# Causal mask of the row maxima moved from VectorE to TensorE, with coarser steps in the order of work

## The edit

In the max steps the mask of the diagonal block is no longer added by VectorE. TensorE adds it to the PSUM slot, with one matmul of 128 columns for each of the two heads (identity times mask, bf16), and VectorE takes the plain maximum. The tile "edge" is gone. In ORDER, the four dependent operations of "peak" become one step, where those of the first head pair stood between max steps of the second. The statistics ("stat", "moments") and the normalised tiles ("xn") of the next sequence were spread over many steps of two units, and stand now in one block at k == 9 of one unit. The step "out", ScalarE's copy of the sums of the first 512 queries, stood behind values(n, 3) at k == 5 and stands now behind the scores of k == 6, ahead of values(n, 4).

```diff
@@ -140,26 +140,6 @@
 
         return [("max", u, e, t, i) for t in range(TB) for i in range(t * P // CHUNK + 1)]
 
-    def peak(u, e):
-
-        return [("peak", u, e, i) for i in range(4)]
-
-    def both_maxima(u):
-
-        late = maxima(u, 1)
-        out = maxima(u, 0) + late[:1]
-        for i, step in enumerate(peak(u, 0)):
-            out += [step] + late[i + 1:i + 2]
-        return out + late[5:] + peak(u, 1)
-
-    def moments(b):
-
-        return [("stat", b, t) for t in range(TB)] + [("moments", b)]
-
-    def xn_tiles(b):
-
-        return [("xn", b, t) for t in range(TB)]
-
     def scores(u, k):
 
         return [("scores", u, k, x) for x in range(parts(k))]
@@ -185,9 +165,9 @@
             out += [("tokens", 0, x), ("qkv", 0, x), ("spread", 0, x)]
         out += [("norm", 0)] + stacks(0, 0) + stacks(0, 1)
         main = [("qkv", 1, 0), ("spread", 1, 0), ("qkv", 1, 1), ("spread", 1, 1), ("norm", 1)]
-        out += spread(main, maxima(0, 0), len(main)) + peak(0, 0)
+        out += spread(main, maxima(0, 0), len(main)) + [("peak", 0, 0)]
         main = [("neg", 0, 0)] + stacks(1, 0)
-        return out + spread(main, maxima(0, 1), len(main)) + peak(0, 1) + stacks(1, 1) + [("neg", 0, 1)]
+        return out + spread(main, maxima(0, 1), len(main)) + [("peak", 0, 1)] + stacks(1, 1) + [("neg", 0, 1)]
 
     def period(n):
 
@@ -205,20 +185,18 @@
                 main += [("norm", n + 2)]
             if k == 1 and n:
                 main += [("back", n - 1, 1)]
+            if k == TILES + 2:
+                main += [("out", n, 0)]
             if k == TILES + 4:
                 main += [("back", n, 0)]
             if k >= 2:
                 main += [("values", n, k - 2)]
-            if k == TILES + 1:
-                main += [("out", n, 0)]
             if g == 0 and b and k in (5, 7):
                 main += [("turn", b - 1, (k - 5) // 2)]
             if g == 0 and b and k in (6, 8):
                 main += [("project", b - 1, (k - 6) // 2, i) for i in range(2)]
-            if g == 0 and b + 1 < B and k > 1:
-                main += moments(b + 1)[k - 2:k - 1]
-            if g == 1 and b + 1 < B and k < 4:
-                main += xn_tiles(b + 1)[2 * k:2 * k + 2]
+            if g == 0 and b + 1 < B and k == 9:
+                main += [("moments", b + 1), ("xn", b + 1)]
             if g == 1 and b + 1 < B and k in (6, 7):
                 main += [("tokens", b + 1, k - 6)]
             if g == 1 and k == 8:
@@ -227,13 +205,13 @@
         main += stacks(n + 2, 0) + [("values", n, NS - 2)] + stacks(n + 2, 1) + [("values", n, NS - 1), ("out", n, 1)]
         if not more:
             return main
-        fill = both_maxima(n + 1)
+        fill = maxima(n + 1, 0) + [("peak", n + 1, 0)] + maxima(n + 1, 1) + [("peak", n + 1, 1)]
         out = spread(main, fill, end)
-        at = out.index(("peak", n + 1, 0, 3))
+        at = out.index(("peak", n + 1, 0))
         later = [i for i, s in enumerate(out) if i > at and s[0] == "scores"][2]
         return out[:later] + [("neg", n + 1, 0)] + out[later:] + [("neg", n + 1, 1)]
 
-    ORDER = moments(0) + xn_tiles(0) + first()
+    ORDER = [("moments", 0), ("xn", 0)] + first()
     for n in range(UNITS):
         ORDER += period(n)
     ORDER += [("back", UNITS - 1, 1)]
@@ -281,7 +259,6 @@
         kT = sb("kT", [P, 3, PAIRS, L], F32R)
         mxp = sb("mxp", [P, TB, HG, CHUNKS])
         mx = sb("mx", [P, TB, HG])
-        edge = sb("edge", [P, CHUNK])
         neglo = sb("neglo", [P, TB, HG])
         prob = sb("prob", [P, PROBS, HG, QC])
         oT = sb("oT", [P, 2, QC])
@@ -393,10 +370,6 @@
             @block.gpsimd
             def _(pool):
                 set_constants(pool, c)
-                pool.memset(edge[:], 0.0)
-                pool.drain()
-                pool.affine_select(out=edge[:, CHUNK - P:], in_=edge[:, CHUNK - P:], compare_op=ALU.is_ge, fill=-1e30,
-                                   base=0, pattern=[[-1, P]], channel_multiplier=1)
 
                 def root(b):
 
@@ -459,14 +432,12 @@
 
                 for step in ORDER:
                     what = step[0]
-                    if what == "stat":
-
-                        b, t = step[1:]
-                        if t == 0:
-                            dve.wait_ge(s_x[b], 16)
-                        v.bn_stats(stats[:, t, :], tile(b, t))
-                    elif what == "moments":
-
+                    if what == "moments":
+
+                        b = step[1]
+                        dve.wait_ge(s_x[b], 16)
+                        for t in range(TB):
+                            v.bn_stats(stats[:, t, :], tile(b, t))
                         dve.drain()
                         for t in range(TB):
                             v.bn_aggr(mv[:, t, :], stats[:, t, :])
@@ -474,8 +445,8 @@
                         v.tensor_scalar(vpe[:], mv[:, :, 1], LN_EPS, None, ALU.add).then_inc(s_var, 1)
                     elif what == "xn":
 
-                        b, t = step[1:]
-                        if (b, t) == (0, 0):
+                        b = step[1]
+                        if b == 0:
 
                             dve.wait_ge(s_w, WLOADS)
                             dve.wait_ge(s_init, 1)
@@ -490,9 +461,10 @@
                         dve.wait_ge(s_rstd, b + 1)
                         if b:
                             copied(dve, ("tokens", b - 1, 1))
-                        last = v.tensor_scalar(xn[:, t, :], tile(b, t), mv[:, t, 0:1], rstd[:, t:t + 1], ALU.subtract, ALU.mult)
-                        if t == TB - 1:
-                            last.then_inc(s_xn, 1)
+                        for t in range(TB):
+                            last = v.tensor_scalar(xn[:, t, :], tile(b, t), mv[:, t, 0:1], rstd[:, t:t + 1],
+                                                   ALU.subtract, ALU.mult)
+                        last.then_inc(s_xn, 1)
                     elif what == "spread":
 
                         u, x = step[1:]
@@ -512,29 +484,23 @@
                         n = min(CHUNK, (t + 1) * P - i * CHUNK)
                         dve.wait_ge(s_deep, DEEP_AT[step] + 2)
                         for h in range(2):
-                            got = dslot(step, h)[:, 0:n]
-                            peak = mxp[:, t, 2 * e + h, i:i + 1]
-                            if i * CHUNK + n == (t + 1) * P:
-                                v.tensor_tensor_reduce(got, got, edge[:, CHUNK - n:], 1.0, LOWEST, ALU.add, ALU.max,
-                                                       peak).then_inc(s_dve, 1)
-                            else:
-                                v.tensor_reduce(peak, got, AX_X, ALU.max).then_inc(s_dve, 1)
+                            v.tensor_reduce(mxp[:, t, 2 * e + h, i:i + 1], dslot(step, h)[:, 0:n], AX_X, ALU.max
+                                            ).then_inc(s_dve, 1)
                     elif what == "peak":
 
-                        u, e, i = step[1:]
+                        u, e = step[1:]
                         pair = mxp[:, :, 2 * e:2 * e + 2, :]
                         mine = mx[:, :, 2 * e:2 * e + 2]
                         rest = neglo[:, :, 2 * e:2 * e + 2]
                         st = qs[:, u % 2].rearrange("p t (h n) -> p t h n", n=KC)[:, :, 2 * e:2 * e + 2, :]
                         dve.drain()
-                        if i == 0:
-                            v.tensor_tensor(mine, pair[:, :, :, 0], pair[:, :, :, 1], ALU.max)
-                        elif i == 1:
-                            v.tensor_scalar(st[:, :, :, 3 * DH].bitcast(F32R), mine, -1.0, None, ALU.mult)
-                        elif i == 2:
-                            v.tensor_tensor(rest, st[:, :, :, 3 * DH], mine, ALU.add)
-                        else:
-                            v.tensor_scalar(st[:, :, :, 3 * DH + 1].bitcast(F32R), rest, -1.0, None, ALU.mult).then_inc(s_neg, 1)
+                        v.tensor_tensor(mine, pair[:, :, :, 0], pair[:, :, :, 1], ALU.max)
+                        dve.drain()
+                        v.tensor_scalar(st[:, :, :, 3 * DH].bitcast(F32R), mine, -1.0, None, ALU.mult)
+                        dve.drain()
+                        v.tensor_tensor(rest, st[:, :, :, 3 * DH], mine, ALU.add)
+                        dve.drain()
+                        v.tensor_scalar(st[:, :, :, 3 * DH + 1].bitcast(F32R), rest, -1.0, None, ALU.mult).then_inc(s_neg, 1)
                     elif what == "back":
 
                         u, x = step[1:]
@@ -691,10 +657,15 @@
                             copied(pe, ("stack", u, 2 * e + 1))
                         lo = i * CHUNK
                         hi = min(lo + CHUNK, (t + 1) * P)
+                        edge = hi == (t + 1) * P
                         for h in range(2):
                             at = slice(KC * h, KC * h + KC)
                             last = pe.matmul(dslot(step, h)[:, 0:hi - lo], qT[at, u % 3, e, t * P:(t + 1) * P],
```

(6 more changed lines are left out.)

## What the kernel has to compute

```python
h = layernorm(x)
q, k, v = heads(h @ Wq.T), heads(h @ Wk.T), heads(h @ Wv.T)      # 16 heads of 16
q, k = _layernorm(q, gq, bq), _layernorm(k, gk, bk)
scores = jnp.einsum('nhld,nhmd->nhlm', q, k)
scores = jnp.where(jnp.tril(ones), scores, -1e30)
attn = jax.nn.softmax(scores, axis=-1)
x = x + jnp.einsum('nhlm,nhmd->nhld', attn, v) @ Wo.T + bo
```

## Where the time went without the edit

| | before |
|---|---|
| median of 3 runs | 4081.54 us (4075.86 to 4082.2) |
| the profiled execution's own time | 4081.54 us |
| its span | 4079.7 us |
| PE busy | 3499.5 us, 86% |
| DVE busy | 2554.2 us, 63% |
| ACT busy | 2217.1 us, 54% |
| POOL busy | 1044.8 us, 26% |
| mean granted TensorE clock | 0.908 |

### One profiled run, no edit

How to read it: one execution, slowest core, us unless ns; L and a number is a source line. 1 busy time by engine, 2 the same in 40 slices (tenths; PEclk the granted TensorE clock), 3 DMA queues, 4 the chain that set the end, 5 groups by cost and what they waited for, 6 DMA issues and landing times. The chain is left out here.

```text
span 4079.7 us, 55078 instructions
## 1 busy us (share of the span) xinstructions
PE 3499.5 (86%) x21412; PEld 2544.7 (62%) x21412; DVE 2554.2 (63%) x4350; ACT 2217.1 (54%) x2873; POOL 1044.8 (26%) x924
## 2 busy tenths in 40 slices
PE   4888888888999999996767767777766999999998
PEld 3444454446888889996333333333323888889998
DVE  4666555654443345554999999999996443335564
ACT  1555555554322234442998899889995332224443
POOL 3322223210012201123473272363320002210121
PEclk7889998999999999998777878887777999999999
DMA  3000000001001014332000000000001001012332
GB/s 118 1 1 1 1 1 1 1 1 63 6 24 37 30 41 115 97 89 74 1 1 0 1 1 1 1 1 1 1 1 62 6 7 42 26 49 87 89 93 53
DMA packets 86805, 124.88 MB, mean 31 GB/s; under 512 B 7767, under 2 KB 73257, under 8 KB 86544
## 3 DMA queue, kind: packets, MB, share of 16 engines
q1 hardware_dynamic: 68880, 100.18, 7.3%
q0 software_dynamic: 17664, 21.17, 3.1%
HBM read 85.15 MB, written 42.55 MB: 31 GB/s over the span
## 5 line engine op out<-in xcount | busy, mean ns | idle before, releaser
L1846 DVE TENSOR_TENSOR b_w<-b_w 128x2048 f32<-128x2048 f32 x256 | 583.5, 2310 | 23.9 <-ACT b_w L1924 15.9
L1883 ACT ACTIVATE b_w<-b_ring 128x1024 f32<-128x1024 f32 x512 | 481.8, 1049 | 94.3 <-PE b_ring L1966 93.7
L1924 ACT ACTIVATE b_w<-b_w 128x2048 f32<-128x2048 f32 x256 | 468.1, 1898 | 1.4
L1396 ACT ACTIVATE f2hid<-f2ring 128x512 f32<-128x512 f32 (+2 forms) x256 | 132.6, 518 | 577.4 <-PE f2ring L1476 560.4
L1396 ACT ACTIVATE f1hid<-f1ring 128x512 f32<-128x512 f32 (+2 forms) x256 | 132.6, 518 | 576.6 <-PE f1ring L1476 559.5
L1954 PE MATMUL b_acc<-b_w,b_vg 128*32 128x512 f32 x2048 | 319.9, 705 | 127.8 <-DVE b_w L1846 126.7
L1314 DVE TENSOR_TENSOR f2hid<-f2hid,f2ring 128x512 f32<-128x512 f32 (+2 forms) x256 | 150.1, 586 | 439.7 <-ACT f2hid L1396 439.6
L1314 DVE TENSOR_TENSOR f1hid<-f1hid,f1ring 128x512 f32<-128x512 f32 (+2 forms) x256 | 150.1, 587 | 439.0 <-ACT f1hid L1396 438.9
L620 ACT ACTIVATE a_prob<-a_wide 128x1024 f32<-128x1024 f32 (+1 forms) x320 | 293.0, 944 | 221.5 <-PE a_wide L726 151.8
L518 DVE CUSTOM_DVE_ANT_0 a_deep<-a_deep,a_edge 128x128 f32<-128x128 f32 (+3 forms) x512 | 241.5, 514 | 218.0 <-PE a_deep L696 215.3
L1790 DVE TENSOR_SCALAR b_w<-b_w 128x2048 f32<-128x2048 f32 x256 | 324.8, 1314 | 31.0 <-ACT b_w L1883 30.6
(11 more groups left out here) (342 smaller groups left out, 7017.5 us busy)
## 6 DMA issues: line engine op xcount, KB each, us to landing
X<-expert_in SPq DMA_DIRECT2D x16, 650.0 KB, 5.0
expert_in<-a_zeros SPq DMA_DIRECT2D x8, 650.0 KB, 10.4
X<-in_x SPq DMA_DIRECT2D x4, 1024.0 KB, 10.0
x_mid<-X SPq DMA_DIRECT2D x8, 512.0 KB, 3.2
f1raw_x<-in_rd SPq DMA_DIRECT2D x4, 1024.0 KB
f1raw_xf<-in_rg SPq DMA_DIRECT2D x4, 1024.0 KB, 4.9
f1raw_xf<-in_ru SPq DMA_DIRECT2D x4, 1024.0 KB, 7.0
f1raw_g<-in_rg SPq DMA_DIRECT2D x4, 1024.0 KB, 4.8
```

Source lines behind the costliest of these rows:

```text
L1396: s_eng.activation(hid[:, s % 2, 0:n], slot(step)[:, 0:n], ACT.Silu).then_inc(s_silu, 1)
L1846: v.tensor_tensor(one(m), one(m), one(m), ALU.mult).then_inc(s_wts, 1)
L1883: s.activation(w[:, m, 2 * pair:2 * pair + 2, :].rearrange("p h n -> p (h n)"), slot(at + pair), ACT.Ln, scale=SHEP_EPS ** -2).then_inc(R. ...
L1924: s.activation(one(m), one(m), ACT.Sigmoid, scale=-0.5).then_inc(s_sig, 1)
```

## Measured

Change in run time: +1.3%.

| | before | after |
|---|---|---|
| median | 4080.86 us | 4127.26 us (4123.56 to 4137.19) |
| ratio, 95% interval | | 1.0127 (1.011 to 1.0143) |
| the profiled execution: own time, span | 4081.54, 4079.7 us | 4136.65, 4134.9 us |
| PE / DVE / ACT busy | 3499.5 / 2554.2 / 2217.1 us | 3544.1 / 2524.1 / 2219.4 us |

The change made the kernel slower by 1.27%, some 46 to 52 us: the 22 executions of the changed kernel on record lie between 4123.6 and 4140.4 us, with a median of 4132.3, which is what the ratio goes by, while the 4127.26 is the median of four of them. The profiled execution, 4136.65 us, is one of the longer ones. In the two profiles the stretch from 118 us to the last copy of the first stage (926 us before, 976 us after) grew from 808 to 858 us, which is 50 of the 55 us between the spans.

What follows compares the result with a forecast made beforehand. The prediction took in-order TensorE, the fullest engine of the first stage, as the limit. Its terms, 56 - 20 + 24 + 8 = 68 us on 4081.5, gave about 4148 us, with a range of 4110 to 4190.

Steps and rivals of the forecast that it cites:

- TensorE's queue is the limit: First stage, causal attention: TensorE is fullest, 177.6 of 200 us, and runs in order, so anything added delays all that follows.
- each mask pair counts in full: 256 diagonal score steps on TensorE: each added pair of mask matmuls costs 0.22 us, 56 us together.
- VectorE's relief: 512 accumulator reads removed from VectorE, 72 us; half of each pair hides under the next operation, so 20 us credited.
- the late copy costs 1.5 us in each of 16 units: ScalarE's copy of the first half's sums comes some 1.9 us later, delaying the values matmuls; 24 us in all.
- the block of statistics costs 8 us: Token statistics and normalisation become one block three times; TensorE waits for score slots, perhaps 3 us each, 8 us.
- the closing steps in one block nothing: The closing operations of the maxima, put in one block, were claimed to cost about nothing.
- the terms add up: Whole change: separate costs and savings summed as 56 - 20 + 24 + 8 = 68 us on 4081.5.
- The other side: Score slots' loop through VectorE sets the pace: all 72 us count, mask matmuls fall into waits, near 4060 us; chance 0.07.

## Looking back

### Why the forecast was right in its total and wrong in some of its terms

The forecast was 4148 us (+67), with a range of 4110 to 4190 (its terms, 56 - 20 + 24 + 8, make 68 us on 4081.5, which is 4149.5; the 4148 is that sum rounded down); measured were 4127.3 us, a ratio of 1.0127 (1.011 to 1.0143).

**The main cause.** TensorE paces the first stage and takes its steps in order. The change puts 256 pairs of mask matmuls into its queue and makes it wait for a copy (of the sums of the first 512 queries) that ScalarE now does two exponentials later. The mask part alone on the kernel before (matmuls added, plain maximum on VectorE) took it to 4120.3 us, +1.05%; the late copy alone to 4117.7 us, +0.93%; the two together to 4160.3 us, +1.91%. With the two coarser blocks as well (the closing operations of the maxima as one step, the statistics and normalised tiles in one place), which is the whole change, it is +1.27%. Neither part is the cause by itself: the changed kernel without the mask part is still 0.92% slower than the kernel before, and without the late copy 0.96%.

**That TensorE's queue is the limit, and each mask pair counts in full: right.** 0.22 us a pair, 56 us, was read from how soon the next weight load follows such a pair in the steps that had it already. The matmuls added with nothing taken from VectorE cost 60 us, 0.24 us a pair. The trace shows what the pair costs besides its columns: its weight load starts late. In the kernel before, a 64-row weight load of the next score step started 0.11 us behind that of a 64-row score step; in the kernel after, the 128-row load of the mask started 0.37 us behind such a load:

```profile
504.45 0.19 PEld L696 LDWEIGHTS a_deep<-a_kT,a_qT 64*128 64x128 f32 x2 [0.64 <-DVE a_mxp L518]
504.56 0.19 PEld L720 LDWEIGHTS a_wide<-a_qT,a_kT 64*128 64x128 f32 x2
```

```profile
147.72 0.19 PEld L663 LDWEIGHTS a_deep<-a_kT,a_qT 64*128 64x128 f32 x2 [1.09 <-DVE a_mxp L487]
148.09 0.11 PEld L667 LDWEIGHTS a_deep<-mask_q,identb 128*128 128x128 bf16 x2 [0.19 <-issue]
```

The Trainium skill, page "TensorE: Matmul & The Clock Gate", section "The mechanism", says that a weight load overlaps matmuls in flight only where it goes to other rows of the array (its row group differs). With that the trace agrees.

**That VectorE's relief is worth 20 us of 72: right, where the matmuls are there.** The 72 us are the accumulator reads of the fused add and maximum. With the mask matmuls in place, dropping the fused add and maximum gave 21 us (4141.3 to 4120.3 us). Without them it gave 8 us (ratio 0.9981). So the mask part came to +39 us, where 56 - 20 = 36 us was forecast.

**That the late copy costs 1.5 us in each of 16 units, 24 us: the term was mis-sized, in both directions.** The wait was sized well: in the trace of the kernel with the late copy alone, TensorE waited 24.3 us for it, in 16 waits. But it cost 37 us, for behind such a wait TensorE can be slower. In one unit the 26 matmuls behind the wait took 6.61 us at a granted clock of 0.72, a mixture of the two levels, and in the kernel before, without the wait, 5.02 us at 1.00, which is the level of 2.4 GHz. Around the 16 copies the clock averaged 0.68 with the late copy and 0.79 before. Over the stage TensorE's idle time grew by 21.6 us and the busy time of the very same matmuls by 17.5 us, at a mean clock of 0.88 in place of 0.91. In the changed kernel the same move was worth less, 3 to 13 us (4127.3 against 4124.5 us with the copy put back early; as ratios 1.0127 against 1.0096). Its trace shows a wait for the copy at the same moment as the four closing operations of the maxima (657.8 to 660.2 us), in which TensorE has to wait for VectorE anyway: with the copy put back early its weight load waited 2.64 us there, for a score slot, in place of 2.21 us.

**That the block of statistics costs 8 us, and the closing steps in one block nothing: the first too high, the second near enough.** Alone, they cost 2 us (not told from nothing) and 5 us. With the block of statistics alone, TensorE waited for VectorE behind each of the three blocks, 2.8 to 3.1 us and 8.8 us in all, which is the size that was forecast, and yet the time hardly moved; what makes up for it was not shown. In the changed kernel the waits behind the same three blocks are longer, 8.0, 3.1 and 3.1 us.

**That the terms add up: this is the step that failed.** The four parts alone come to 1.05 + 0.93 + 0.06 + 0.11 = 2.15%, 88 us; the change took 1.27%. By pairs, the mask part and the late copy add up (1.91% together). With the two blocks added, the mask part comes to 0.96% where 1.22% is the sum, and the late copy to 0.92% where 1.10% is the sum; at 0.17% to either side of each ratio these two gaps are hardly told from nothing. Clear of noise is the gap with all parts: adding the two blocks to mask part and late copy made the kernel 28 to 33 us faster (4160.3 us to 4132.3, the median of all 22 executions of the changed kernel, or 4127.3, that of four of them), where the prices of the blocks alone say 7 us slower. The two blocks together, without the other parts, were not run. The forecast total came out near because its terms for the mask and the copy were low as single prices (60 us together against 78 us measured), and the overlap took more than that back.

**What the overlap is made of.** Against the kernel with mask part and late copy but without the blocks, the changed kernel has 16 us more idle TensorE and 42 us less busy TensorE in the stage, and a granted clock of 0.93 in place of 0.89; the same matmuls without the new ones, summed by groups, took 783.3 us in place of 816.1 us. One unit with equal work took 40.7 us at a clock of 0.92 and 50.2 us at 0.69. These are profiles of one execution each, but the mean clock of every execution says the same: 0.901 to 0.907 in the 4 executions without the blocks, 0.910 to 0.917 in the 22 with them. What such a difference is worth can be read from those 22, for they run the same kernel in the same order: at 0.910 they took 4140.0 to 4140.4 us, at 0.917 4123.9 to 4124.7 us, some 2.3 us for each 0.001. By that estimate the step between the two kernels' mean clocks, 0.904 and 0.9135, is worth some 22 us of the 28 between them. So most of what the blocks pay back is, by this estimate, TensorE's clock. The closing operations in one step, alone on the kernel before, have some of it: 14 us more idle, 15 us less busy, 0.92 in place of 0.91. Why the coarser blocks leave a higher clock, with more idle time in all, was not shown, and it is not general: the new order without the mask matmuls, blocks included, ran at 0.903 to 0.905.

**The other side.** The strongest way to a faster kernel, that VectorE's emptying of the three score slots sets the pace, was given 7 in 100. This rival needs the added matmuls to vanish in TensorE's waits and the removed accumulator reads to count in full; 60 us and 8 us, each measured alone, are the reverse.

### What to carry to other kernels

An in-order engine near 90% busy, as here, may have no room for small additions: price them by how soon the next instruction of that engine follows, and count them in full (256 pairs at 0.24 us each here), with the relief elsewhere at a part of its row time (21 us of 72). A wait put into TensorE's queue can cost more than its length, where the matmuls behind it come at the lower clock: in the kernel before 24 us of waits cost 37 us. It can also cost less, as the 8.8 us of waits behind the block of statistics, which cost 2 us. And when several edits move the same in-order stream, prices measured one at a time need not add up: take each part out of the final kernel as well before you say what it costs there.

### What was not expected of the hardware

The granted clock of TensorE fell around waits of about 2 us in a stage where it is near 90% busy (from 1.00 to 0.66 around the wait of 2.06 us at 658 us after the change), and over the stage it moves between 0.88 and 0.94 with the order of the same work. The busy time of the same matmuls follows it, from 778 us at 0.94 to 814 us at 0.88, which is as much as any single part of the change costs. It moves from one execution to the next as well: among 22 executions of the changed kernel the mean clock went from 0.910 to 0.917 and the time from 4140.4 to 4123.6 us, nearly in step.

The fused add and maximum with its accumulator read was hardly slower than the plain maximum: a pair of 512 columns took about 1.4 us, reads included, against 1.29 us, since the read of 0.14 us runs while the next operation starts, as the kernel before shows:

```profile
506.28 0.70 DVE L518 CUSTOM_DVE_ANT_0 a_deep<-a_deep,a_edge 128x512 f32<-128x512 f32 x1
506.90 0.14 DVE L518 DVE_READ_ACCUMULATOR2_ANT a_mxp<- 128x1 f32 x1
506.90 0.73 DVE L518 CUSTOM_DVE_ANT_0 a_deep<-a_deep,a_edge 128x512 f32<-128x512 f32 x1
507.55 0.14 DVE L518 DVE_READ_ACCUMULATOR2_ANT a_mxp<- 128x1 f32 x1
```

Removing 512 of these reads, 72 us of row time, was worth 8 us without the mask matmuls and 21 us with them.

Two VectorE operations of 128x16 in a block of closing steps took 0.92 and 0.90 us, where the median of the same operations was 0.18 us. GpSimd was busy at the time; that this is the reason was not shown.
